# Normalizing the probabilities on GpSimd in one cross-attention layer of a four-layer kernel

## The edit

Each head's probabilities are multiplied in place by one over their sums, by GpSimd, before they are transposed. VectorE takes the reciprocals head by head, one step after the exponential. The widening, the spread transposes and their copies go; the output's eviction becomes a plain copy. The probabilities use eight buffers in place of four, the transposes follow three steps behind, and the product with the values stands one step later.

```diff
-T_LAG2 = 2
+T_LAG2 = 3
...
-                ins = act.activation(Pb[:, k % PS, qt, :], psum[:, k % 2, qt * SEQ:(qt + 1) * SEQ], ACT.Exp,
+                ins = act.activation(Srow[:, k % RS, qt, :], psum[:, k % 2, qt * SEQ:(qt + 1) * SEQ], ACT.Exp,
                                      bias=nmax[:, k % PS, qt:qt + 1], scale=1.0, accum_out=acc)
...
         def ptrans_pe(pe, layer, b, k):
             s = att[layer]
-            pe.wait_ge(s.p, b * NH + k + 1 + PS)
+            pe.wait_ge(s.pn, b * NH + k + 1)
             copied(pe, layer, b, k - 2)
...
-                                      Pb[:, k % PS, qt, kt * P:(kt + 1) * P], ident[:, :])
+                                      Srow[:, k % RS, qt, kt * P:(kt + 1) * P], ident[:, :])
...
+        def att2_step_pool(pool, b, r, k, cur, prev, nxt):
+            if nxt and k == 0:
+                stage2_pool(pool, b + 1)
+            if cur if k else prev:
+                pnorm2_pool(pool, b, k - 1)
...
-        def recip2_dve(dve, b, g):
+        def recip2_dve(dve, b, k):
+
             s = att[2]
-            dve.wait_ge(s.p, b * NH + QUAD * (g + 1) + PS)
-            dve.reciprocal(rrec[:, :, QUAD * g:QUAD * (g + 1)], rsums(b, QUAD * g, QUAD)).then_inc(s.rr, 1)
-
-        def spread2_pe(pe, b, g):
+            b, k = b + k // NH, k % NH
+            dve.wait_ge(s.p, b * NH + k + 1 + PS)
+            dve.reciprocal(rrec[:, :, k:k + 1], rsums(b, k, 1)).then_inc(s.rr, 1)
+
+        def pnorm2_pool(pool, b, k):
+
             s = att[2]
...
+            b, k = b + k // NH, k % NH
+            pool.wait_ge(s.rr, b * NH + k + 1)
+            x = Srow[:, k % RS, :, :]
+            pool.tensor_tensor(x, x, rrec[:, :, k:k + 1].broadcast_to([P, TPB, SEQ]), ALU.mult).then_inc(s.pn, 1)
...
         def onorm2_dve(dve, b, g):
...
-            dve.tensor_tensor(OT2[:, 2 * g:2 * g + 2, :], psum[:, 4, :].rearrange("p (c t) -> p c t", c=DC),
-                              Rsb2[:, :, :], ALU.mult).then_inc(s.on, 1)
+            dve.tensor_copy(OT2[:, 2 * g:2 * g + 2, :], psum[:, 4, :].rearrange("p (c t) -> p c t", c=DC)
+                            ).then_inc(s.on, 1)
...
-        PV_AT, SPREAD_AT, NORM_AT, WIDEN_AT = 6, 7, 8, 5
+        PV_AT, NORM_AT = 7, 8
...
             if cur:
                 max_dve(dve, 2, b, k)
+            if cur if k else prev:
+                recip2_dve(dve, b, k - 1)
             if k >= T_LAG2:
                 if cur:
                     pcopy_dve(dve, 2, b, k - T_LAG2)
```

More of the change, by code:

```diff
@@ L201, in build @@
         OT2 = arena[:, 16384:18432].rearrange("p (m t) -> p m t", m=8)
-        Rsb2 = arena[:, 18432:18944].rearrange("p (c t) -> p c t", c=DC)
         CTb = arena[:, 18944:19456].rearrange("p (c t) -> p c t", c=DC)
@@ L248, in __init__ @@
                 if n == 2:
-                    s.pt, s.rx, s.on = sem("a2_pcopy"), sem("a2_widened"), sem("a2_onorm")
+                    s.pt, s.pn, s.on = sem("a2_pcopy"), sem("a2_pnorm"), sem("a2_ocopy")
                     return
@@ L262, in build @@
         ld_k2 = sem("ld_k2")
-        spread2, spread2_out = sem("b2_spread"), sem("b2_spread_out")
         wo2_done, wo2_out = sem("b2_wo"), sem("b2_wo_out")
@@ L632, in pcopy_dve @@
             s = att[layer]
-            dve.wait_ge(s.t, b * NH + k + 1 + PS)
+            dve.wait_ge(s.t, b * NH + k + 1 + RS)
             dve.wait_ge(s.av, b * QUAD + k // QUAD + 1)
@@ L1084, in stage2_pool @@
             pool.tensor_copy(CTb[:, :, :], CT[:, :, bs(b)]).then_inc(staged2, 1)
+        def att2_step_pool(pool, b, r, k, cur, prev, nxt):
[3 more added lines that the diff above has]
+                pnorm2_pool(pool, b, k - 1)
         def att2_pool(pool):
             stage2_pool(pool, 0)
-            with pool.Fori(1, BATCH) as b:
-                stage2_pool(pool, b)
+            att2_loop(pool, att2_step_pool)
         def scores2_pe(pe, b, r, k):
@@ L1154, in onorm2_dve @@
             dve.wait_ge(s.av, b * QUAD + g + 3)
-            dve.wait_ge(spread2_out, b * QUAD + g + 1)
             if g == 0 and not (isinstance(b, int) and b == 0):
                 dve.wait_ge(wo2_done, b * 1)
-            dve.tensor_tensor(OT2[:, 2 * g:2 * g + 2, :], psum[:, 4, :].rearrange("p (c t) -> p c t", c=DC),
-                              Rsb2[:, :, :], ALU.mult).then_inc(s.on, 1)
+            dve.tensor_copy(OT2[:, 2 * g:2 * g + 2, :], psum[:, 4, :].rearrange("p (c t) -> p c t", c=DC)
+                            ).then_inc(s.on, 1)
         def wo2_pe(pe, nb, qt):
@@ L1165, in wo2_pe @@
                 pe.wait_ge(s.on, nb * QUAD + 2)
-                pe.wait_ge(spread2_out, nb * QUAD)
+                if not (isinstance(nb, int) and nb == 1):
+                    pe.wait_ge(wo2_out, nb * 1 - 1)
             for m in range(8):
@@ L1268, in att2_step_pe @@
                 wo2_pe(pe, b, k - 5)
-            if (at := group_at(k, SPREAD_AT)) and (of := of_batch(b, cur, prev, at)):
-                spread2_pe(pe, *of)
         def att2_step_act(act, b, r, k, cur, prev, nxt):
@@ L1276, in att2_step_act @@
                 y2_act(act, b)
-            if (at := group_at(k, WIDEN_AT)) and (of := of_batch(b, cur, prev, at)):
-                widen2_act(act, *of)
             if nxt and k in FILL_AT and not 4 <= FILL_AT[k] < 8:
                 take2_act(act, b + 1, 1 - r, FILL_AT[k])
-            if (at := group_at(k, SPREAD_AT)) and (of := of_batch(b, cur, prev, at)):
-                spread2_act(act, *of)
         def att2_step_dve(dve, b, r, k, cur, prev, nxt):
@@ L1291, in att2_step_dve @@
                 pcopy_dve(dve, 2, b - 1, NH + k - T_LAG2)
-            if (at := group_at(k, WIDEN_AT)) and (of := of_batch(b, cur, prev, at)):
-                recip2_dve(dve, *of)
             if nxt and k in FILL_AT and 4 <= FILL_AT[k] < 8:
@@ L2192, in _ @@
                     pe.sem_inc(att[n].s, 1)
-            pe.sem_inc(att[2].t, PS)
+            pe.sem_inc(att[2].t, RS)
             pe.sem_inc(att[2].av, 2)
```

## The program it belongs to

```python
q = (query @ Wq + bq).reshape(b, sq, N_HEAD, KEY_DIM)
k = (key @ Wk + bk).reshape(b, key.shape[1], N_HEAD, KEY_DIM)
v = (value @ Wv + bv).reshape(b, value.shape[1], N_HEAD, VALUE_DIM)
scores = jnp.einsum('bqhd,bkhd->bhqk', q, k) / TEMP
attn = jax.nn.softmax(scores, axis=-1)
out = jnp.einsum('bhqk,bkhd->bqhd', attn, v).reshape(b, sq, N_HEAD * VALUE_DIM)
out = out @ Wo + bo + residual
...
return (out - mu) * jax.lax.rsqrt(var + EPS) * ln_gamma + ln_beta
```

## The kernel as it stood

| | before |
|---|---|
| median of 3 runs | 2670.09 us (2662.97 to 2672.68) |
| profiled execution | 2676.58 us, span 2674.8 us |
| PE busy | 2245.8 us, 84% of the span |
| DVE, ACT, POOL busy | 1076.6, 949.5 and 577.1 us |
| a stretch of layer 2's attention (1220 to 1280 us) | PE 54.19, DVE 31.04, ACT 29.29, POOL 0.61 us busy of 60 |
| waits before the scores in it (L1101, eight batches) | 34.3 us, 33.3 of them for ACT's exponential |

### Profiler output for the unedited kernel

One profiled execution on the slowest core, in us unless ns is written; L12 is line 12 of the kernel. 1 busy time (PEld: TensorE's weight loads), 2 busy tenths in 40 slices (PEclk: granted clock), 3 DMA queues, 4 the chain that ended last, 5 costly groups with the idle time before them and its releaser, 6 DMA issues.

```text
span 2674.8 us, 39304 instructions
## 1 busy us (share of the span) xinstructions
PE 2245.8 (84%) x12662; PEld 1639.8 (61%) x12662; DVE 1076.6 (40%) x3428; ACT 949.5 (35%) x2257; POOL 577.1 (22%) x797
## 2 busy tenths in 40 slices
PE   3997688799999939998998699999996599819992
PEld 2664365556787826666665566678883266608982
DVE  5787466411222254545445521111005567512222
ACT  2885366111111114444444221222222277502220
POOL 2862484220000040000000040000006077140004
PEclk7998799799999969999999699999998899859996
DMA  6780674212665540000000211046652277112223
GB/s 141 126 174 18 99 131 59 96 39 99 203 204 183 181 143 1 1 1 1 0 1 1 83 67 38 0 138 230 208 183 73 40 124 115 54 66 91 98 91 104
DMA packets 135354, 247.65 MB, mean 93 GB/s; under 512 B 14800, under 2 KB 114684, under 8 KB 125760
## 3 DMA queue, kind: packets, MB, share of 16 engines
q1 hardware_dynamic: 126016, 221.42, 31.8%
q0 software_dynamic: 9216, 24.72, 2.9%
HBM read 192.94 MB, written 53.61 MB: 92 GB/s over the span
## 4 chain that ended last, share of the span: by engine, by line
PE 67%; DVE 7%; issue 6%; DMA 6%; POOL 6%; ACT 5%; SPq 1%; DVEq 0%; POOLq 0%; ACTq 0%
PE psum L1852 16%; PE psum L1865 11%; PE psum L1596 7%; PE psum L1610 6%; PE psum L1056 3%; PE psum L1101 3%; DMA arena<-yrows,Srow 2%; PE psum L1168 2%; PE psum L592 2%; PE psum L1116 2%; DMA arena<-parts 2%; PE psum L902 2%; PE psum L1049 2%; PE psum L652 2%; PE psum L624 2%
## 5 line engine op out<-in xcount | busy, mean ns | idle before, releaser
L1852 PE MATMUL psum<-arena 128*128 128x256 f32 (+1 forms) x2328 | 446.8, 350 | 3.0 <-DVE arena L1915 2.7
L1852 PEld LDWEIGHTS psum<-arena 128*128 128x128 f32 x2328 | 385.3, 191 | 60.1 <-issue 10.9
L1816 POOL DMA_INDIRECT arena<-yrows,Srow x96 | 93.1, 969 | 1067.0 <-DMA yrows<-arena 1038.7
L1865 PE MATMUL psum<-arena 128*128 128x256 f32 x1336 | 309.9, 383 | 0.0
L552 DVE CUSTOM_DVE_ANT_0 Srow<-psum,biasL 128x256 f32<-128x256 f32 (+1 forms) x640 | 221.9, 393 | 129.5 <-PE psum L535 125.9
L1865 PEld LDWEIGHTS psum<-arena 128*128 128x128 f32 x1336 | 244.1, 190 | 46.0 <-issue 17.7
L1927 DVE TENSOR_TENSOR arena<-arena,psum 128x256 f32<-128x256 f32 (+1 forms) x234 | 87.9, 376 | 413.6 <-ACT arena L1901 413.6
L605 ACT ACTIVATE PTb<-psum 128x512 f32<-128x512 f32 (+1 forms) x384 | 213.2, 560 | 97.7 <-PE psum L592 95.0
L592 PE MATMUL psum<-ident,Srow 128*128 128x128 f32 x1408 | 224.5, 279 | 3.3 <-ACT PTb L605 2.1
L535 PE MATMUL psum<-arena 96*128 96x256 bf16 (+1 forms) x768 | 148.2, 278 | 77.2 <-DMA arena<-parts 74.1
L579 ACT ACTIVATE Srow<-Srow,nmax 128x256 f32<-128x256 f32 (+1 forms) x384 | 165.8, 483 | 83.9 <-DVE nmax L552 83.9
(11 more groups left out here) (279 smaller groups left out, 3080.6 us busy)
## 6 DMA issues: line engine op xcount, KB each, us to landing
arena<-parts SPq DMA_DIRECT2D x288, 128.0 KB, 6.1
arena<-in_f1r SPq DMA_DIRECT2D x23, 1408.0 KB, 6.3
arena<-in_f2r SPq DMA_DIRECT2D x20, 1156.0 KB, 5.7
arena<-in_f2r SPq DMA_DIRECT2D x20, 1024.0 KB, 5.0
arena<-in_f1r SPq DMA_DIRECT2D x23, 768.0 KB, 4.9
parts<-HT SPq DMA_DIRECT2D x32, 384.0 KB, 3.1
arena<-xrows SPq DMA_DIRECT2D x46, 256.0 KB, 4.6
yrows<-arena SPq DMA_DIRECT2D x46, 256.0 KB, 2.2
```

Source lines behind the costliest of these rows:

```text
L1816: pool.indirect_dma_start(YG[:, t % 4, k, :], None, yrows[0:rows, :], bass.IndirectOffsetOnAxis(g_idx[:, k, t:t + 1], 0)).then_inc(moe.g[t ...
L1852: mm = pe.matmul(psum[0:w, bank + bk, 0:tok], wv[:, kc, k * P:k * P + w], XT[:, s, kc, 0:tok], start=(kc == 0), stop=(kc == DC - 1))
L1865: mm = pe.matmul(psum[:, 4 + s, t * D:(t + 1) * D], hidT[0:w, k, t * P:(t + 1) * P], d[0:w, k, :], start=(k == 0), stop=(k == nf - 1))
```

## On the chip

Change in run time: -0.62%.

| | before | after |
|---|---|---|
| median of 13 runs | 2670.46 us (2662.97 to 2677.64) | 2653.98 us (2644.67 to 2662.73) |
| ratio to before, 95% interval | | 0.9938 (0.9925 to 0.9951) |
| span of the profiled execution | 2674.8 us | 2650.0 us |

The change takes 16.5 us off, 0.62%.

The account below looks back on a forecast made before the run. The prediction took layer 2's attention to be bound by TensorE and its in-order waits. Gains of 2.65 us per batch, some 18.5 us over seven batches, plus about 1.5 in the first made 20 us: 2650 us, range 2637 to 2663.

Parts of the forecast that it names:

- The wait at step 7: TensorE's spread transpose waiting 1.47 us for the residual add goes; its stretch shrinks from 9.4 to about 7.6 us.
- the next limit: VectorE's chain behind the removed wait, about 6.5 us plus an exp of 1.1 us; the scores still wait.
- The spread transpose at step 3: On TensorE, its removal gives 0.45 us per batch.
- One copy less in ScalarE's chain around the square root: ScalarE's chain around the square root loses one copy, 0.6 us gained per batch.
- The reciprocals beside VectorE's chain at step 15: Removing the spread transpose there gives nothing; a reciprocal lengthens VectorE's chain by 0.2 us.
- No new wait for the multiply with three heads of lag: GpSimd's multiply, 1.06 us per head, should end before its transposes are due, so TensorE gets no new wait.
- The sum: 2.65 us per batch, some 18.5 us over seven overlapping batches, about 1.5 us in the first: 20 us.
- The slower outcome that had been feared: Multiply takes twice its time, transposes wait about 1 us in half the heads: 2714 us; slower by over 0.5%: 0.06.

## Review

### Why the prediction was right, and where steps of it missed

The main cause of the measured gain is one wait in TensorE's queue. The layer handles the 16 heads of a batch in sixteen steps. Before the change a transpose of widened reciprocals stood at the end of step 7 and needed the bank of PSUM, the memory that TensorE writes, which VectorE empties with the first residual addition (L1184); as VectorE evicted the new values (L1077) first, TensorE stood 1.47 us:

```profile
1221.51 0.69 DVE L1077 TENSOR_TENSOR ACC<-psum,arena 128x512 f32<-128x512 f32 x1 [1.03 <-PE psum L1049]
1222.12 0.68 DVE L1184 TENSOR_TENSOR xtmp<-psum,bo_bc 128x512 f32<-128x512 f32 x1
```

That is how it was in the six batches that have a batch before and one behind; in the last batch the same transpose waited 1.47 us too, there without values ahead of the addition. The change removed that transpose and with it the wait. Reordering VectorE in the old kernel, so that the addition comes first, gave 9.2 us alone by the medians; putting the wait back into the changed kernel left 5.1 of its 16.5 us. The rest is three transposes of about 0.44 us a batch that went from a full TensorE queue, less what the added work costs, and what the first and the last batch give.

Point by point, with the forecast of 2650 us (2637 to 2663) against 2653.98:

- **The wait at step 7, forecast 1.8 us a batch with its transpose: measured 2.10**, of which the wait is 1.66 (what the reordering alone gave) and the transpose 0.44. VectorE was forecast as the next limit, and it is: the scores of step 10 wait 1.62 us as before. But its chain had been added up from durations. In the changed kernel's trace each pass starts before the row ahead of it ends (start us, us):

```profile
1216.12 0.74 DVE L1179 BATCH_NORM_STATS2 lnst<-xtmp 128x6 f32<-128x256 f32 x2
1216.79 0.67 DVE L542 TENSOR_REDUCE nmax<-psum 128x2 f32<-128x512 f32 x1
1217.38 0.16 DVE L1129 RECIPROCAL rrec<-rsum 128x2 f32 x1
1217.45 0.67 DVE L634 COPY PTb<-psum 128x512 f32<-128x512 f32 x1
```

  The maximum of 0.67 us is followed after 0.59. From the eviction of the values to the scores of step 10 the trace has 7.1 us (1211.55 to 1218.66) where 7.6 had been added up; before it was 9.2 (1221.51 to 1230.72) where the forecast read 9.4.
- **The spread transpose at step 3, forecast 0.45 us: measured 0.44.**
- **One copy less in ScalarE's chain around the square root, forecast 0.6 us: measured 0.38** (the stretch from the scores of step 10 to those of 14 fell from 14.35 to 13.97, and 0.43 of it is the transpose that left TensorE at step 11). This step failed in its reason, and that the number came near is luck: the copy's 0.6 us was hardly on the path. Before the change ScalarE ended that copy at 1240.86 us, only 0.2 us after VectorE's maximum (1240.65) on which the next exponential depends. With the copy gone, the reload of the exponential's table waits 1.04 us for VectorE's maximum, which waits for the scores:

```profile
1226.27 1.14 PE L1104 MATMUL psum<-arena 64*128 64x256 f32 x8
...
1227.46 0.69 DVE L542 TENSOR_REDUCE nmax<-psum 128x2 f32<-128x512 f32 x1 [4.18 <-PE psum L1104]
...
1228.26 1.28 ACT L612 ACT_TABLE_LOAD   x1 [1.04 <-DVE nmax L542]
```

  The scores of step 14 come 6.35 us behind those of step 12, against 6.30 before.
- **The reciprocals beside VectorE's chain at step 15, forecast 0.2 us lost: measured 0.55.** This is the term that was mis-sized, and for a cause that the forecast had not counted: the multiply was priced on GpSimd alone. While it runs, VectorE's passes that read SBUF only are held up, 0.69 us becoming 1.17. With the multiply cut to one column the stretch was 5.78 us in place of 6.26, so 0.48 us is that, and the reciprocals (158 ns each) hardly count: 0.07 us is left for them and for the later product.
- **No new wait for the multiply with three heads of lag: right**, 0.9 us in the whole layer. With two heads the steady batches took the same time (58.49 us against 58.42), but in the last one transposes waited up to 2.25 us, and it took 60.1 us against 55.0.
- **The sum, forecast 2.65 us a batch and 20 us in all: measured 2.37 a batch, 16.5 in all (13 to 20 by the interval).** Seven batches had been counted alike, and the first with 1.5 us. In the traces six are alike, 14.2 us together; the last gives 4.2 and the first 0.8 at an undisturbed clock. Why the last batch gives more than the others was not taken apart; in part it is the granted clock, which averaged 0.70 from 1437 to 1442 us before, behind a wait of 2.60 us, in a stretch that took 6.18 us there and 4.47 us after, at 1.00.

The slower outcome that had been feared, a multiply of twice its length exposed before the transposes, did not come: it took 1.04 us.

### What to carry to other kernels

Look in the trace for the instruction at which an in-order queue stands, and ask which buffer it wants and what the releasing engine did first. Here swapping two VectorE steps gave over half of what a rewrite of the normalization gave (9.2 of 16.5 us by the medians). When work moves to GpSimd, price it on VectorE as well: passes of VectorE that read SBUF alone and meet it on a chain that TensorE waits for get longer, and a run with a tiny operand in the same instruction shows by how much. Lag that hides a slow engine under other work has to be sized for the stretch where that other work ends, such as the last batch here, where two heads of lag left waits that three did not.

### What the runs showed of the hardware that was not expected

VectorE and GpSimd held each other up on operands in SBUF. Beside the multiply of 1.04 us the first affine pass (two operands in SBUF, 512 columns) took 1.17 us in place of 0.69 and ended 0.55 us after the multiply; the update of X took 1.17 in place of 0.74; and GpSimd's staging copy took 1.07 in place of 0.61 when the update ran first. With the multiply cut to one column the affine passes were back at 0.69 us, while the update still took 0.98 to 1.13 where the staging copy started ahead of it. VectorE's maximum and copy that read PSUM kept their means beside as many multiplies (686 and 676 ns after, 686 and 683 before).

The Trainium skill, page "SBUF — State Buffer", section "SBUF: two separate sides", says that the port pair these two engines share is an exclusive lock: whoever starts first, a GpSimd instruction or a VectorE one with two SBUF inputs, keeps it for the whole instruction while the other is blocked. By that rule a pass that starts behind a multiply should finish about one pass-length after it. The trace comes near to that: 0.55 us after the multiply's end, for a pass of 0.69 us, and the affine passes are back at 687 ns once the multiply is 198 ns long. Where the other 0.14 us went is not shown.
